# Layer norms that only subtract the mean, with 1/std applied where the products are read, in a four-layer cross-attention and FFN kernel

**Trace summary.** The page is one execution under the profiler, slowest core; times in us unless marked ns, Lnnn a source line. Parts: engine busy times, 40 slices in busy tenths (PEclk is TensorE's granted clock), DMA queues, the critical chain, the costliest instruction groups (busy, mean ns, idle before and its releaser), DMA issues.

```text
span 321.9 us, 3923 instructions; the slowest of 8 cores (320.3 to 321.9 us)
## 1 busy us (share of the span) xinstructions
PE 304.3 (95%) x1398; PEld 176.0 (55%) x1398; DVE 188.8 (59%) x317; ACT 127.9 (40%) x251; POOL 9.5 (3%) x15
## 2 busy tenths in 40 slices
PE   2999989989999999999999999998999999999995
PEld 2344544454556535544456665666444666677872
DVE  1204532799975582447678766764139987656631
ACT  3322212435412541464566654622246445435311
POOL 0000100000211001000000000000000000000010
PEclk9999999999999999999999999999999999999999
DMA  7999999999999566877747775624999646000000
GB/s 179 295 344 309 333 326 334 343 305 329 334 323 232 198 240 249 291 263 263 254 154 255 254 261 190 220 114 114 276 318 362 244 158 236 0 0 2 0 1 33
DMA packets 11967, 71.89 MB, mean 223 GB/s; under 512 B 1462, under 2 KB 2358, under 8 KB 3756
## 3 DMA queue, kind: packets, MB, share of 16 engines
q1 hardware_dynamic: 11792, 71.57, 66.6%
q10 hardware_dynamic: 156, 0.08, 0.1%
HBM read 71.38 MB, written 0.26 MB: 223 GB/s over the span
## 4 chain that ended last, share of the span: by engine, by line
PE 85%; DVE 5%; ACT 4%; issue 3%; DMA 1%; DVEq 0%; ACTq 0%
PE bank L1042 42%; PE bank L1017 7%; PE bank L1024 7%; PE bank L1011 7%; PE o_banks L1261 5%; PE bank L1110 5%; PE bank L1236 3%; PE bank L1246 2%; PE bank L1271 2%; PE bank L1173 1%; DMA identity<-in_ident 1%; ACT w_high L390 1%; DVE w_low L689 1%; PE bank L1166 1%; PE bank L1094 1%
## 5 line engine op out<-in xcount | busy, mean ns | idle before, releaser
L1042 PE MATMUL bank<-w_ring,oT 128*128 128x512 f32 x144 | 66.5, 597 | 0.1
L1042 PE MATMUL bank<-w_ring,l_rows 128*128 128x512 f32 x136 | 63.1, 601 | 2.1 <-ACT l_rows L438 1.6
L689 DVE TENSOR_TENSOR w_low<-w_ring,w_high 128x2048 fp32r<-128x2048 f32 x23 | 52.5, 2288 | 10.1 <-ACT w_high L390 10.0
L390 ACT ACTIVATE w_high<-w_ring 128x1024 fp32r<-128x1024 f32 x46 | 45.7, 1048 | 0.0
L1042 PEld LDWEIGHTS bank<-w_ring,oT 128*128 128x128 f32 x144 | 25.6, 190 | 25.6 <-issue 24.4
L1042 PEld LDWEIGHTS bank<-w_ring,l_rows 128*128 128x128 f32 x136 | 24.1, 190 | 27.2 <-issue 24.8
L442 ACT ACTIVATE qT<-bank 128x512 f32<-128x512 f32 x25 | 14.8, 592 | 46.3 <-PE bank L1110 46.2
L484 ACT ACTIVATE s_sb<-s_sb 128x256 f32<-128x256 f32 (+1 forms) x24 | 11.7, 488 | 30.2 <-DVE s_sb L892 30.1
L1110 PEld LDWEIGHTS bank<-identity,rows 128*128 128x128 f32 x128 | 15.8, 141 | 12.0 <-issue 9.0
L1042 PE MATMUL bank<-w_ring,cT 128*128 128x512 f32 x48 | 22.1, 592 | 0.0
L1261 PE MATMUL o_banks<-pT,v 64*128 64x256 f32 (+1 forms) x96 | 19.6, 413 | 2.4 <-ACT pT L495 2.4
(11 more groups left out here) (148 smaller groups left out, 366.9 us busy)
## 6 DMA issues: line engine op xcount, KB each, us to landing
w_ring<-in_w SPq DMA_DIRECT2D x64, 1024.0 KB, 7.6
packed<-in_packed SPq DMA_DIRECT2D x1, 512.0 KB, 25.5
up_F<-in_upF SPq DMA_DIRECT2D x2, 256.0 KB, 18.7
bias_F<-in_biasF SPq DMA_DIRECT2D x2, 256.0 KB, 21.6
gate_w<-in_gF SPq DMA_DIRECT2D x1, 504.0 KB, 20.3
up_F<-in_upF SPq DMA_DIRECT2D x1, 448.0 KB, 24.6
x<-in_x SPq DMA_DIRECT2D x1, 256.0 KB, 3.5
l_rows<-in_ctx SPq DMA_DIRECT2D x1, 256.0 KB, 3.8
```

Source lines behind the costliest of these rows:

```text
L390: nc.scalar.activation(high_area(n)[:, half], ring[n % RING][:, half], ACT.Copy).then_inc(w_hi, 1)
L689: nc.vector.tensor_tensor(low_area(n), ring[n % RING][:, :], high_area(n).bitcast(F32), ALU.subtract).then_inc(w_lo, 1)
L1042: ins = nc.tensor.matmul(dst, lhs(c), w[:, c, :], start=first and c == 0, stop=last and c == KC - 1)
```

**Timings so far.**

- time, median of 3 runs: 325.58 us (323.86 to 327.06)
- profiled execution, span of the slowest core: 321.9 us (cores 320.3 to 321.9)
- own time of the profiled execution: only its span is on the page: 321.9 us from first to last instruction; the three timed runs are others
- TensorE busy: 304.3 us (95%)
- VectorE busy: 188.8 us (59%)
- ScalarE busy: 127.9 us (40%)
- chain that ended last: PE 85%, DVE 5%, ACT 4%, issue 3%, DMA 1%
- granted TensorE clock, mean: 1.000
- HBM read: 71.38 MB, 223 GB/s over the span

**Reference program.**

```
x = x + L0_xattn(layernorm(x), ctx)       # one head, rmsnorm of q and k
x = x + L0_ffn(layernorm(x))              # F0: base + top 2 of 28 low-rank experts
x = x + L1_xattn(layernorm(x), ctx)       # 32 heads, rope on q and k
x = x + L1_ffn(layernorm(x))              # F1: 4-bit weight, bias
x = x + L2_xattn(layernorm(x), ctx)       # 32 heads, rmsnorm of each head's q and k
x = x + L2_ffn(layernorm(x))              # F2: top 2 of 4 low-rank experts
x = x + L3_xattn(layernorm(x), ctx)       # 32 heads, keys and values of ctx and of x
x = x + L3_ffn(layernorm(x))              # F3: base + bias + softmax mix of 8 experts
layernorm(x) = (x - mean) / sqrt(var + 1e-5)
```

**Patch.** A layer norm (but the first) only subtracts the mean; 1/std multiplies the result where it is read from PSUM: in the rope, in the copies of L3's rows, in the sum of an FFN, and as the scale of the gates' Exp. L2's queries are normed per head, so there eps is scaled by var + 1e-5 instead. The turns of x for phases 2, 3, 4 and 5 move from behind a ctx block into it (two matmuls before its end, or one plain matmul before it). `keep_clock(7)` is gone; L3's values block of ctx lies around F2's middle and its product up. (A constant L2_PHASE = 4 and a semaphore are new too.)

```diff
@@ -60,6 +60,7 @@
 
 
 VALUE_STEPS = (1, 2)
+L2_PHASE = 4
 
 
 def layer_blocks(lay):
@@ -217,6 +218,7 @@
         lg, top8, idxf = small[:, 56:88], small[:, 88:96], small[:, 96:98]
         gate_d, gate_e, gate_a, gate_r = [small[:, 98 + i:99 + i] for i in range(4)]
         norm_w, tables = small[:, 162:163], small[:, 164:188]
+        eps_rows = small[:, 188:189]
         fn_t, _, _, qn_t, kn_t, norms = [tables.rearrange("p (c r) -> p r c", r=ROWS_IN)[:, i, :] for i in range(ROWS_IN)]
         gates, gates2 = small[:, 104:132], small[:, 132:160]
@@ -412,7 +414,9 @@
 
             def norm_heads(use):
                 act.wait_ge(var_heads, nth(NORMED, use))
-                root(rn, ss, 1.0 / HD, eps5, root_heads)
+                if use[1] == "q":
+                    act.wait_ge(eps_scaled, 1)
+                root(rn, ss, 1.0 / HD, eps_rows if use[1] == "q" else eps5, root_heads)
 
             def by_half(area, j):
                 return area[:, j * 2:j * 2 + 2, :]
@@ -547,10 +551,11 @@
             def ffn(f, between=None):
 
                 act.wait_ge(gate_in, ("F0", "F2", "F3").index(f.name) + 1)
+                act.wait_ge(root_x, f.phase + 1)
                 if f.mix:
-                    nc.scalar.activation(gates[:, 0:f.experts], gates[:, 0:f.experts], ACT.Exp, accum_out=gate_a).then_inc(gate_out, 1)
+                    nc.scalar.activation(gates[:, 0:f.experts], gates[:, 0:f.experts], ACT.Exp, scale=rstd, accum_out=gate_a).then_inc(gate_out, 1)
                 else:
-                    nc.scalar.activation(gate_e, gate_d, ACT.Exp).then_inc(gate_out, 1)
+                    nc.scalar.activation(gate_e, gate_d, ACT.Exp, scale=rstd).then_inc(gate_out, 1)
                 if between:
                     between()
                 copy_probs(f.name, f.chunks * P, f.chunk, 1.0 if f.mix else f.scale)
@@ -639,8 +644,8 @@
 
             ffn(F0, lambda: turned_keys("L1", 1))
             norm_x(2)
+            plain_x(2)
             values("L1", 1)
-            plain_x(2)
             high_x(2)
             attend("L1")
             norm_x(3)
@@ -693,23 +698,31 @@
                 dve.wait_ge(x_hi, SPLIT_PHASES.index(phase) + 1)
                 nc.vector.tensor_tensor(xT[1], turned(x32), xT[0].bitcast(F32), ALU.subtract).then_inc(x_lo, 1)
 
-            def layer_norm(phase, between=None):
+            def layer_norm(phase):
 
                 chain(nc.vector.bn_stats(stats, x[:, :]))
                 nc.vector.bn_aggr(mv, stats).then_inc(var_x, 1)
-                if between:
-                    between()
+                if phase == 0:
+                    dve.wait_ge(root_x, phase + 1)
+                    nc.vector.tensor_scalar(xn[:, :], x[:, :], mv[:, 0:1], rstd, ALU.subtract, ALU.mult).then_inc(xn_ready, 1)
+                    return
+                dve.wait_ge(var_x, phase + 1)
+                dve.wait_ge(turn_full, nth(TURNS, ("x", phase - 1)))
+                nc.vector.tensor_scalar(xn[:, :], x[:, :], mv[:, 0:1], None, ALU.subtract).then_inc(xn_ready, 1)
+                if phase == L2_PHASE:
+                    nc.vector.tensor_scalar(eps_rows, mv[:, 1:2], 1e-5, 1e-5, ALU.add, ALU.mult).then_inc(eps_scaled, 1)
                 dve.wait_ge(root_x, phase + 1)
-                if phase >= 1:
-                    dve.wait_ge(turn_full, nth(TURNS, ("x", phase - 1)))
-                nc.vector.tensor_scalar(xn[:, :], x[:, :], mv[:, 0:1], rstd, ALU.subtract, ALU.mult).then_inc(xn_ready, 1)
 
             def add_sum(name, biases=0):
 
                 if biases:
                     dve.wait_ge(bias_added, biases)
                 dve.wait_ge(*summed(name))
-                nc.vector.tensor_tensor(x[:, :], sum_bank[:, :], x[:, :], ALU.add).then_inc(x_added, 1)
+                if name in FFNS:
+                    nc.vector.scalar_tensor_tensor(out=x[:, :], in0=sum_bank[:, :], scalar=rstd, in1=x[:, :],
+                                                   op0=ALU.mult, op1=ALU.add).then_inc(x_added, 1)
+                else:
+                    nc.vector.tensor_tensor(x[:, :], sum_bank[:, :], x[:, :], ALU.add).then_inc(x_added, 1)
                 dve.wait_ge(x_added, nth(SUMS, name))
 
             def rows_of(use):
@@ -731,10 +744,18 @@
                 src = heads(dense_bank[n % 2][:, :])
                 table = lambda c, w: cst[:, c:c + w].unsqueeze(1).to_broadcast([P, GH, w])
                 h2 = HD // 2
-                nc.vector.tensor_tensor(heads(rope_a[:, :]), src, table(C_COS, HD), ALU.mult)
                 tb = heads(rope_b[:, :])
-                nc.vector.tensor_tensor(tb[:, :, 0:h2], src[:, :, h2:HD], table(C_SIN, h2), ALU.mult)
-                nc.vector.tensor_tensor(tb[:, :, h2:HD], src[:, :, 0:h2], table(C_SIN + h2, h2), ALU.mult).then_inc(rotated, 1)
+                if use[1] == "q":
+
+                    def part(dst_, of, by):
+                        return nc.vector.scalar_tensor_tensor(out=dst_, in0=of, scalar=rstd, in1=by, op0=ALU.mult, op1=ALU.mult)
+                else:
+
+                    def part(dst_, of, by):
+                        return nc.vector.tensor_tensor(dst_, of, by, ALU.mult)
+                part(heads(rope_a[:, :]), src, table(C_COS, HD))
+                part(tb[:, :, 0:h2], src[:, :, h2:HD], table(C_SIN, h2))
+                part(tb[:, :, h2:HD], src[:, :, 0:h2], table(C_SIN + h2, h2)).then_inc(rotated, 1)
                 dve.wait_ge(rotated, nth(ROTATED, use))
                 dve.sem_inc(dense_free[n % 2], 1)
                 if use not in POOL_ADDS:
@@ -756,7 +777,10 @@
                 n = DENSE.index(use)
                 dst = rows_of(use)
                 dve.wait_ge(dense_full, n + 1)
-                nc.vector.tensor_copy(dst, dense_bank[n % 2][:, :]).then_inc(rows_ready, 1)
+                if use == ("L3", "k", "ctx"):
+                    nc.vector.tensor_copy(dst, dense_bank[n % 2][:, :]).then_inc(rows_ready, 1)
+                else:
+                    nc.vector.tensor_scalar(dst, dense_bank[n % 2][:, :], rstd, None, ALU.mult).then_inc(rows_ready, 1)
                 dve.wait_ge(rows_ready, nth(ROWS, use))
                 dve.sem_inc(dense_free[n % 2], 1)
@@ -945,7 +969,7 @@
                         n = DENSE.index(("L3", "v", "x"))
                         dve.wait_ge(dense_full, n + 1)
                         for b, place in l3_rows("x"):
-                            ins = nc.vector.tensor_copy(v[0][place, b * D:(b + 1) * D], dense_bank[n % 2][place, :])
+                            ins = nc.vector.tensor_scalar(v[0][place, b * D:(b + 1) * D], dense_bank[n % 2][place, :], rstd[place, :], None, ALU.mult)
                         ins.then_inc(dense_free[n % 2], 1)
                         for n in split_in(lay, i):
                             low_w(n)
@@ -1213,8 +1237,7 @@
             turn_rows(("L1", "k", 1))
             turn_middle(F0)
             experts_up(F0)
-            dense_ctx(("L1", "v", 1))
-            turn_x(2)
+            dense_ctx(("L1", "v", 1), {2: lambda: turn_x(2)})
             pe.wait_ge(ctx_lo, 1)
 
             def attend(lay):
@@ -1321,23 +1344,17 @@
                                        ahead).then_inc(wo_done, 1)
 
             attend("L1")
-            dense(("L2", "k", 0), ctx_rows)
-            turn_x(3)
+            dense(("L2", "k", 0), ctx_rows, None, {5: lambda: turn_x(3)})
             pe.wait_ge(x_added, nth(SUMS, "L1"))
             base(F1, True).then_inc(sum_full, 1)
             turn_rows(("L2", "k", 0))
-            dense(("L2", "k", 1), ctx_rows)
-            turn_x(4)
+            dense(("L2", "k", 1), ctx_rows, None, {5: lambda: turn_x(4)})
             attend("L2")
-            dense(("L3", "k", "ctx"), ctx_rows)
-            turn_x(5)
+            dense(("L3", "k", "ctx"), ctx_rows, None, {5: lambda: turn_x(5)})
             gate(F2)
             turn_rows(("L3", "k", "ctx"))
-            keep_clock(7)
             pe.wait_ge(x_added, nth(SUMS, "L2"))
-            turn_middle(F2)
-            experts_up(F2)
-            dense(("L3", "v", "ctx"), ctx_rows)
+            dense(("L3", "v", "ctx"), ctx_rows, None, {2: lambda: turn_middle(F2), 5: lambda: experts_up(F2)})
             turn_x(6)
             attend("L3")
             keep_clock(12)
```

More of the change, by code:

```diff
@@ L238, in build @@
         o_full, o_copied, o_lo, wo_done = sem("o_full"), sem("o_copied"), sem("o_lo"), sem("wo_done")
-        squared, act_step, eps_ready = sem("squared"), sem("act_step"), sem("eps_ready")
+        squared, act_step, eps_ready, eps_scaled = sem("squared"), sem("act_step"), sem("eps_ready"), sem("eps_scaled")
         var_x, root_x, var_heads, root_heads, root_l0 = sem("var_x"), sem("root_x"), sem("var_heads"), sem("root_heads"), sem("root_l0")
```

**Effect.** Faster: a run takes 0.5% less time than it did.

| | before | changed |
|---|---|---|
| time, median of 20 runs | 324.51 us | 322.69 us |
| ratio to the kernel before, 95% interval | | 0.995 (0.993 to 0.9969) |
| time of the profiled execution, beside its span | (span 321.9 us) | 323.99 us, span 322.2 us |
| cores of the profiled execution | 320.3 to 321.9 us | 317.3 to 322.2 us |

The kernel is 0.5% faster, about 1.6 us (1.0 to 2.3 by the interval). Runs in which cores of a die were disturbed (a mean clock of 0.94 or less there, and spans over 10 us longer) are left out of the ratio and of every count of cores; the new norms alone were hit so often by this that they have no ratio.

What follows compares the result with a forecast made beforehand. TensorE was taken to bound the kernel, with short gaps around each layer norm to win: 0.8 + 0.55 + 0.35 + 0.5 + 0.55 + 0.25 = 3.0 us, to 322.6. With a little allowed back: 322.8 us, 8 in 10 between 320.8 and 325.2.

Steps and rivals of the forecast that it cites:

- six terms: Gains at L1's start 0.8, F1 0.55, L2's first query 0.35, F2's gate 0.5, L3's first query 0.55, before F3 0.25 us.
- Multiplying by 1/std costs nothing: Where products are read: each still takes one VectorE operation of the same size as before, so no time is added.
- The term of 0.55 us: F2's gate to L3's first query: x's chain is the limit, only the second root wait (0.60) leaves it, minus 0.55 us.
- the strongest way to the other side: Idle 2 us before L3 lowers some core's clock; L3's first products run at half speed, about 327 us; over 1% slower: 0.06.

**Why the prediction was nearly right in time and wrong on what stands in it.**

The forecast was 322.8 us, 0.9% under a first median of 325.58. Measured were 322.69 us, but beside a kernel before that took 324.51 over 20 runs: the change brought 0.5%, 1.6 us (1.0 to 2.3), and not the 3.0 us of the forecast's sum. That the time itself came out within 0.1 us is luck: the gain was 1.4 us short of the sum, and the first median of the kernel before lay 1.1 us above its median over 20 runs.

The main cause of the measured outcome is two effects of opposite sign. Each core wins 3.1 us: 3.3 us around its layer norms, less 0.3 us in L1's attention. And about half the cores (67 of 128) lose 1.7 us of it again, because the granted clock falls from 2.4 to 1.2 GHz for a few microseconds at the start of L3, behind a 1.9 us gap of TensorE. The metric takes the slowest core, and each of the 16 runs had one that fell. With eight filler matmuls in the gap no core of 32 fell, and the kernel took 0.9896 of the time before (0.9824 to 0.9968).

- **The gain around the norms.** The sum had six terms: 0.8, 0.55, 0.35, 0.5, 0.55 and 0.25 us. Start to start they measured 0.77, 0.63, 0.43, 0.62, 0.52 and 0.37, together 3.3 us. The mechanism held as well: the subtraction no longer waits for 1/std, so at the moved turns x is ready when TensorE has two passes of a ctx block left, and these cover ScalarE's copy. Neither half does this alone. From the second norm's statistics to the last matmuls the kernel before took 283.7 us; with only the norms changed 1.1 us less, with only the turns moved 0.3 less, with both, and F2's order as before, 2.9 less, and with the whole change 3.1 less on the cores that kept their clock.
- **Multiplying by 1/std costs nothing.** Wrong by about 0.3 us, which the sum put at nothing. Around a norm it does cancel: a VectorE read with the per-row factor took 0.75 us where the plain one took 0.69, and the subtraction with one factor less 0.49 for 0.55. But in L1 TensorE waits for VectorE to rotate the queries; that wait grew from 0.43 to 0.61 us, another of 0.18 us appeared, and from L1's first query to the next norm 74.15 us went by and not 73.89. With only the norms changed the loss was there as well, 0.4 us, and with only the turns moved it was not. It and the better terms above nearly cancel, which is why the sum of 3.0 us is so close to the 3.1 measured.
- **The values block around F2's middle.** That this brings little, since x has to pass gate, middle, sum and statistics anyway, was right. In the changed kernel with the old order put back, the first query of L3 started 3.50 us behind the sum of x and not 3.30; in the kernel before, the new order alone won nothing from F2's gate to that query (9.04 us for 9.03). The term of 0.55 us was put down to the vanished wait for 1/std alone; that gave 0.3 of the 0.52 measured, and the order the other 0.2.
- **The step that failed.** The forecast said that TensorE would idle some 2 us before x is turned, and then put the fall of the clock aside as the strongest way to the other side, at 0.06 for slower by over 1%, and allowed 0.2 us for it and the like in the likeliest case. The idle time was as foretold, 1.9 us, and the clock fell on half the cores, so that every run had some. Its price was also named too high: 16 matmul passes took 8.80 us and not 7.11, so 1.7 us and not the 4 us that 327 us would need. A likeliest case with 3.1 us won and 1.7 us lost on the slowest core would have given 1.4 us, inside the measured 1.0 to 2.3.
- **The idle time is the cause.** In the kernel before, the new order of F2 alone (the values block around its middle, the seven clock keepers gone) left 2.45 us of idle time: all 56 cores fell, their median rose from 320.8 to 322.5 us, and the time was 1.0034 of before (0.9992 to 1.0075). In the changed kernel with the old order, and with it the seven clock keepers (matmuls that nobody reads), none of 72 cores fell, and the kernel took 0.9913 (0.9874 to 0.9952).

By the Trainium skill, page "TensorE: Matmul & The Clock Gate", section "Part 1: The HAM clock gate (the "warmup" mystery)", the clock has two states, 1.2 and 2.4 GHz, and an activity monitor, whose window runs freely and is not reset when a kernel starts, chooses between them. The trace agrees: the stretches read 0.50 and 1.00, and cores with one and the same 1.9 us gap in the same run came out on either side.

What stays open: over the 16 runs the cores that fell have a median 2.5 us above those that did not, of which the fall explains 1.7. The rest lies ahead of it: in the profiled execution the five cores that fell reached the second norm at a median of 33.6 us and the three others at 32.9, and two cores that turned x within 0.05 us of each other, one fallen and one not, ended 1.8 us apart. Whether cores that are late fall more often for a reason was not tried.

**What to carry to other kernels.**

Shortening the chain ahead of a product and moving the product's preparation into the block before it are one change: tried apart, each may look worthless. When a filler is replaced by real work that used to come later, the later place is left empty: measure the idle time that appears there, and where the slowest of eight cores counts, price a clock that falls on half of the cores as a fall in every run. A read that got a little dearer is free only where nobody waits for its engine: here 0.06 us more for a read of 128x512 came to 0.3 us in L1, where TensorE waits for the result. The cheap repair is filler matmuls in the gap, as long as they end before the awaited data comes.

**What the runs showed of the hardware.**

- An idle stretch of 1.9 us, with dense work on both sides, was enough to send the granted clock to 0.50 on about half of the cores; 2.45 us did it on all 56; behind gaps between matmuls of up to 0.83 us, as all these kernels have elsewhere, it fell on none.
- The fall came behind the gap: the clock read 1.00 in the idle stretch itself, and 0.50 in the plain float32 products that followed, until it rose again: on core 7 from 225.7 us to about 229, and 1.7 us were lost. With the 2.45 us gap it read 0.82 already in the stretch with the transposes.
- A VectorE operation of 128x512 float32 that reads PSUM and takes one more per-row factor took 0.75 us, 0.06 more than without; one from SBUF with a factor less took 0.49 in place of 0.55.
- Apart from the fall of the clock the cores agree closely: over a stretch of some 280 us, from the second norm to the last matmuls, the eight cores of one execution of the kernel before lay within 0.11 us of each other, and those of the changed kernel with fillers within 0.11 us too.
